# The order of VectorE's copies and scans in a selective-scan step

### Which function is being tuned?

```python
def _ssm(x, dbc_w, dtp_w, dtp_b, A_log, Dp):          # d 256, n 16, L 1024
    A = -jnp.exp(A_log)
    dbc = jnp.einsum('bld,ed->ble', x, dbc_w)
    delta, Bm, Cm = jnp.split(dbc, [DT_RANK, DT_RANK + D_STATE], axis=-1)
    delta = jax.nn.softplus(jnp.einsum('blr,dr->bld', delta, dtp_w) + dtp_b)
    dA = jnp.exp(delta[..., None] * A)
    dBu = delta[..., None] * Bm[:, :, None, :] * x[..., None]
    # h = dA_t * h + dBu_t ;  y_t = sum_n h[d, n] * C_t[n]
    ...
    return y + x * Dp

def _block(x, p):                                      # 12 of these, one after the other
    ...
    xp = jnp.einsum('bld,ed->ble', xn, pw) + pb        # xn: layer norm of x
    z = jax.nn.silu(xp)
    xf = jax.nn.softplus(jnp.einsum('bld,ed->ble', xp, cfw) + cfb)
    x1 = _ssm(xf, dbcw, dtpw, dtpb, alog, dp)
    xb = jax.nn.softplus(jnp.einsum('bld,ed->ble', xp[:, ::-1, :], cbw) + cbb)
    x2 = _ssm(xb, dbcw, dtpw, dtpb, alog, dp)[:, ::-1, :]
    return x1 * z + x2 * z + skip
```

### What was edited?

VectorE issued its copy of a turned half behind the first scan of a step. It now issues it behind the second, ahead of the step's dense parts. The instructions, their sizes and the waits that each has are the same.

```diff
@@ -860,8 +860,7 @@
                     initial = state[:, m // 4, h, m % 4:m % 4 + 1] if q % 2 else 0.0
                     dve.tensor_tensor_scan(way(out[:, h, :]), way(psA[:, h, :]), way(du[:, s % 4, h, :]),
                                            initial, ALU.mult, ALU.add).then_inc(scan_done, 1)
-                    if h == 0:
-                        copy_turned(*place(i, q, m, COPY))
+                copy_turned(*place(i, q, m, COPY))
                 others()
```

### What did one profiled run look like?

One profiled execution on the slowest core, in us unless ns is written; L12 is line 12 of the kernel. 1 busy time (PEld: TensorE's weight loads), 2 busy tenths in 40 slices (PEclk: granted clock), 3 DMA queues, 4 the chain that ended last, 5 costly groups with the idle time before them and its releaser, 6 DMA issues. The chain is left out here.

```text
span 20274.3 us, 410818 instructions
## 1 busy us (share of the span) xinstructions
PE 17468.8 (86%) x118569; PEld 9555.2 (47%) x118569; DVE 17753.5 (88%) x17703; ACT 18149.2 (90%) x31445; POOL 17931.8 (88%) x7684
## 2 busy tenths in 40 slices
PE   7888888888888888888888888888888888888886
PEld 4444444444444444444444444444444444444443
DVE  7888888888888888888888888888888888888897
ACT  8999989999999989999899989999899999999895
POOL 7988988999889888989889898889889998898894
PEclk9999999999999999999899999999999999999998
DMA  3333333333333333333333333333333333333332
GB/s 109 104 103 104 104 101 104 104 102 103 102 103 104 103 102 103 102 103 103 104 103 103 105 103 100 103 105 104 102 104 104 102 103 103 103 104 103 102 103 92
DMA packets 1078147, 2087.21 MB, mean 103 GB/s; under 512 B 118160, under 2 KB 118560, under 8 KB 1062688
## 3 DMA queue, kind: packets, MB, share of 16 engines
q1 hardware_dynamic: 1075616, 2057.47, 31.7%
HBM read 1935.32 MB, written 130.08 MB: 102 GB/s over the span
## 5 line engine op out<-in xcount | busy, mean ns | idle before, releaser
L794 POOL TENSOR_TENSOR du<-u,bB 128x1024 f32<-128x1024 f32 x6144 | 14408.2, 2382 | 1028.0 <-DVE hE L861 1028.0
L436 PE MATMUL psT<-const,hE 128*128 128x128 f32 x49152 | 8063.1, 299 | 1848.9 <-ACT hT L609 1287.6
L651 ACT ACTIVATE psA<-delta,negA 128x512 f32<-128x512 f32 x12288 | 8739.2, 711 | 960.9 <-DVE hE L861 855.8
L436 PEld LDWEIGHTS psT<-const,hE 128*128 128x128 f32 x49152 | 5823.8, 150 | 6386.1 <-ACT hT L609 3366.6
L861 DVE TENSOR_TENSOR_SCAN hE<-psA,du 128x512 f32<-128x512 f32 x6144 | 7180.8, 1210 | 1474.7 <-ACT psA L651 762.5
L861 DVE TENSOR_TENSOR_SCAN hE<-psA,state,du 128x512 f32<-128x512 f32 x6144 | 7580.2, 1272 | 652.2 <-ACT psA L651 498.2
L609 ACT ACTIVATE hT<-psT 128x512 f32<-128x512 f32 x9984 | 6072.1, 608 | 503.0 <-PE psT L436 493.9
L464 PE MATMUL psY<-hT,pick 128*32 128x256 f32 x49152 | 4205.7, 416 | 110.1 <-issue 106.8
L464 PEld LDWEIGHTS psY<-hT,pick 128*32 128x32 f32 x49152 | 993.6, 111 | 2554.8 <-issue 1641.5
L823 POOL TENSOR_TENSOR delta<-delta,a_dt 128x1024 f32<-128x1024 f32 x384 | 909.2, 2368 | 937.1 <-ACT a_dt L743 934.6
L552 PE MATMUL psD<-xp,w 128*128 128x512 f32 x3072 | 1716.1, 643 | 3.5 <-ACT a_conv L673 1.8
(11 more groups left out here) (122 smaller groups left out, 13697.5 us busy)
## 6 DMA issues: line engine op xcount, KB each, us to landing
bB<-b_rows SPq DMA_DIRECT2D x6144, 256.0 KB, 3.2
w<-w_in SPq DMA_DIRECT2D x96, 1047.0 KB, 4.9
xc<-x_layers SPq DMA_DIRECT2D x192, 512.0 KB, 4.8
x_res<-x_layers SPq DMA_DIRECT2D x192, 512.0 KB, 4.8
x_layers<-x_res SPq DMA_DIRECT2D x192, 512.0 KB, 4.4
b_rows<-rows SPq DMA_DIRECT2D x384, 32.0 KB, 3.0
x_layers<-x_in SPq DMA_DIRECT2D x16, 512.0 KB, 15.4
image<-x_layers SPq DMA_DIRECT2D x8, 1024.0 KB, 14.2
```

What stands on the lines that cost most here:

```text
L436: return pe.matmul(out, data, ident, start=start, stop=stop, is_transpose=True, skip_group_check=True)
L651: nc.scalar.activation(psA[:, h, :], delta[:, q % 2, h, :], ACT.Exp, scale=negA[par][:, h, n:n + 1]).then_inc(dA_ready, 1)
L794: nc.gpsimd.tensor_tensor(du[:, s % 4, :, :], u[:, q % 2, :, :], bB[:, ring, :].unsqueeze(1).broadcast_to([P, H2, T]), ALU.mult).then_inc( ...
```

### How fast was the old version?

| | before |
|---|---|
| median of 3 runs | 20277.72 us (20269.74 to 20278.24) |
| the profiled execution | 20276.06 us, span 20274.3 us |
| TensorE matmul busy | 17468.8 us (86%) |
| VectorE busy | 17753.5 us (88%) |
| ScalarE busy | 18149.2 us (90%) |
| GpSimd busy | 17931.8 us (88%) |

### What happened to the run time?

The edit cost 2.6% of the run time.

| | before | after |
|---|---|---|
| median | 20276.32 us (4 runs) | 20814.69 us (4 runs, 20801.19 to 20819.03) |
| ratio after to before | | 1.0265, 95% interval 1.0247 to 1.0283 |
| span of the profiled execution | 20274.3 us | 20814.3 us |
| ScalarE busy | 18149.2 us | 18175.8 us |
| VectorE busy | 17753.5 us | 17842.8 us |

The kernel became 538 us slower. The engines are busy for nearly as long as before (all four within 0.6%); what grew is the time in which they wait. ScalarE, the busiest one, stood idle for 20274.3 - 18149.2 = 2125 us before and for 20814.3 - 18175.8 = 2639 us after, 513 us more, nearly the whole loss.

A forecast was written before the change was run, and what follows sets the result against it. No engine alone bounds it; how engines hand work to each other sets the end. ScalarE's later copies, 146 to 200 us, less 100 to 130 us of gains, summed to about +50 us: 20,330 us, range 20,100 to 20,560.

The forecast's parts named there:

- the gains: ScalarE's exponential behind the second scan goes up to 0.56 us sooner; at most 150 us of VectorE's waits for TensorE are hidden.
- the path of the loss: VectorE's later copy frees the PSUM half later, TensorE turns later, ScalarE's copy behind the earlier exponential starts 0.2 us later.
- 730 to 1000 cases: Late ScalarE copies, from TensorE's 730 matmul waits for VectorE's copy upward; at 0.2 us each, 146 to 200 us of ScalarE.
- 100 to 130 us of gains: Part of the exponential's earlier start and VectorE's hidden waits taken to reach the end, set against the loss.
- the parts of the 0.2 us: VectorE's copy ends about 10056.9, TensorE starts 0.14 us later, takes 0.66 us; ScalarE's copy starts 0.2 us later than 10057.57.
- the stretch that was read: The step shown before the change, where the moved scan would run from 10055.05 to 10056.33, the copy to about 10056.9.
- The way to the other side that was named: ScalarE's late copies fall in its idle time (855.8 us for scans), hidden waits count in full: about 20,130 us; faster 0.31.

### Why was the prediction wrong?

The forecast was 20,330 us (20,100 to 20,560), a loss of some 50 us; the kernel took 20,814.69, a loss of 538. The direction was the likeliest of the three and the path in front of ScalarE's copies was the one named; the size was wrong by a factor of ten, because of a wait that the sum had no term for and of gains that were set against the loss and did not come out in the time.

**The main cause, as measured.** psT is the PSUM tile into which TensorE turns (transposes) the scans' outputs, one half after the other. VectorE's copy takes one half out of it, and TensorE can't turn the next pair into that half before. Moved behind the second scan, the copy ends about 1.2 us later, in 2304 steps. TensorE's waits for it went from 512.0 us (730 times) to 1902.5 us (1746 times), and ScalarE's waits for the turned halves, which it copies itself, from 493.9 to 1103.2 us. With VectorE's order left alone and only the release of the half held back to the end of the second scan, the kernel took 20,652 us beside 20,276, so 376 us of the loss come with the release alone. With the release cut out (VectorE fills hT with a constant, TensorE doesn't wait for it), the same instruction behind both scans or between them made 19,841 and 19,810 us: 31 us. Without the release, the order of VectorE's work cost 0.16%.

**What was right: the gains.** The prediction said that ScalarE's exponential behind the second scan could go 0.56 us sooner, and that of VectorE's own waits for TensorE in front of the copy (198.6 us) at most 150 us would be hidden. In one step, compared in both traces, the exponential started 0.6 us sooner; the exponentials' waits for scans fell by 430 us in all, and VectorE's waits in front of its copy to 8.0 us.

**What was right: the path of the loss.** It said that ScalarE's copy of the next half comes right behind the exponential that was sped up, and would wait there for TensorE, so that the gain is lost in front of it. So it is: ScalarE's copies waited for TensorE's turn 1585 times after, 570 before.

**The step that failed: what the sum left out, and what it took off.** The forecast took 730 to 1000 cases in which ScalarE's copy starts 0.2 us later, 146 to 200 us of ScalarE, less 100 to 130 us of gains that reach the end.

- The wait goes on behind the turn, and the forecast had no term for this. TensorE's dense matmuls (projections and other work of an item) stand behind the late turn in its order, and ScalarE's waits for four of their outputs grew: in front of the instructions that write the tiles delta (from 172.6 to 279.4 us), bc_hi (154.7 to 192.6), xp (12.2 to 127.7) and xf (6.8 to 86.8), 340 us together. With VectorE's order left alone and only the release held back they grew by 291 us, while in front of ScalarE's copies and exponentials the balance was 265 - 256 = 9 us; ScalarE's idle time grew by 275 us in that run.
- The gains of 100 to 130 us did not come out in the time. On ScalarE the copies' new waits less the exponentials' saved ones are 609 - 430 = 179 us; the gain is in this figure already. With the 340 us it makes 519 us, and ScalarE's idle time grew by 513. VectorE saved 191 us in front of its copy and waited 759 us longer for exponentials in front of its scans (1260.7 to 2019.9).
- The 179 us lie within the forecast's 146 to 200 us, and ScalarE's copies had 1015 more waits (570 to 1585) where 730 to 1000 cases were expected. Part of this is luck, since the parts of the 0.2 us don't hold. TensorE starts its turn 0.05 us after the copy's end (10055.77 against 10055.05 + 0.67), and not 0.14 us, which counts from the next scan's start, so the stretch that was read gives less than 0.1 us. And in that step ScalarE's copy came 0.52 us later: TensorE's turn took 1.11 us instead of 0.66, at a granted clock of 0.50 (1.2 GHz) from 10134 to 10136 us, after TensorE had stood idle for 2.21 us. Over the whole span the clock changed little (mean granted clock 0.918 before and 0.913 after, 299 and 301 ns for a turn's matmul).
- The number of times that TensorE waited before is no count of the cases. After, it waits for the copy 1746 times in 2304 steps, where it did 730 times before. A release that came in time shows no wait in the old profile, however little it had to spare.

These sums say where ScalarE stood idle, and not what each wait would give back if it went. With the release cut out, the late fill has 220 us more of waits for bc_hi than the fill between the scans (249.7 and 30.1 us) and is only 31 us longer.

The Trainium skill says on "PSUM — Partial Sum Buffer", in "Engine vs sequencer instructions", that the queues of ScalarE and VectorE are strictly first in, first out, and that matmuls start in program order. The trace of after agrees: the first of three scans starts at 10134.56 us and all take 3.63 us, so the second had ended by about 10137.0, but the exponential that needs it starts at 10138.13, behind a copy that waited 0.96 us for TensorE.

**The way to the other side that was named** was that ScalarE's late copies would fall into idle time which it has anyway (855.8 us before scans). ScalarE's idle time in front of exponentials did shrink by half, but 609 us of new waits came in front of its copies and 340 us in front of dense outputs.

**What stays open.** 376 and 31 us make 407 of 538. The remaining 131 us were not isolated. In the runs with only the release held back, VectorE's second scan is not moved forward and the mean granted clock was 0.923 to 0.929 rather than 0.913; which of the two matters, or whether late release and late data add up to more together, no run tells. The pair with the release cut out is also over 430 us faster than the kernel before, with a shorter instruction in place of the copy (485 ns against 667) and GpSimd busy for 90% of the span, so another limit may hide part of what the order costs there.

### What carries over to other kernels?

Where one engine's instruction frees a buffer for which another engine waits, its place in the order can set that engine's pace, whatever the first engine gains by it: moved across one 1.2 us scan later it cost 2.65%, moved one scan earlier (ahead of both) it gave 1.26%, with the same instructions. To price such a move, don't count the waits that the old profile shows; count the cases whose slack is smaller than the shift, and follow each through the whole in-order queue of the engine that waits, to what stands behind it. And a wait that grows is not yet the cause: the scans' longer waits for exponentials looked like a loss of VectorE's order, but they grew with the release alone as well (from 1260.7 to 1594.4 us) and were nearly equal in both orders when the release was cut (1296.4 and 1313.9).

### What was unexpected of the hardware?

In the pair in which VectorE multiplies two SBUF operands (the same tile twice) in place of its copy, this product of 128x512 float32, counted from its start, took 1728 ns on average between the scans and 1644 ns behind them, where the copy of the same size out of PSUM took 667 ns and a fill of it 485 ns. Single products took from 0.66 us to 4.89 us between the scans and to 2.90 us behind them, so the product is not slow in itself; GpSimd's du rose from 2382 to 2476 and 2484 ns beside it. The Trainium skill has on "SBUF — State Buffer", in "SBUF: two separate sides", that a VectorE instruction with two SBUF inputs and a GpSimd instruction that reads SBUF exclude each other for their whole length. GpSimd is busy for 83 to 86% of these runs, so the long durations agree with it, though no run here turned GpSimd off to prove it.
